# Key and value states of a gated slot attention summed in PSUM and copied by ScalarE, queries in quadrants, the gate ahead of the reciprocal

## The chip, the core and the metric

The kernel runs on one core of a Trainium2 chip. The metric is the device time of one execution in microseconds (us). Before the change it is 1366.8 us, the median of 3 runs (1366.7 to 1366.85). The engines are TensorE (PE, whose weight loads stand in the trace as PEld), VectorE (DVE), ScalarE (ACT), GpSimd (POOL) and SyncE (SP), which issues all DMAs.

## The reference

A block of attention and a feed-forward block, both with layer norm ahead and a residual, over x of 4 x 512 x 512 in fp32. The feed-forward block is not touched. The attention has 16 heads with keys of 64, values of 128 and 64 slots:

```python
z = cumlogsumexp(s, axis=time)                 # s = clip(x @ Ws, -32, 32), 64 slots a head
g = exp(z_previous - z);  p = exp(s - z)
hk = hk * g_t[..., None, :] + k_t[..., None] * p_t[..., None, :]   # step_k, 64 x 64 a head
ok_t = einsum('bhk,bhkm->bhm', q_t, hk)
pv = softmax(ok)                                                    # over the slots
hv = hv * g_t[..., None] + p_t[..., None] * v_t[..., None, :]       # step_v, 64 x 128 a head
ov_t = einsum('bhm,bhmv->bhv', pv_t, hv)
o = rmsnorm(ov) * g_norm_weight * silu(x @ Wg);  x = x + o @ Wo
```

With e = exp(s) and c = its running sum, p and the product of all g reduce to e and 1/c. So both states are plain running sums of k times e, and of e times v, over time, and 1/c is multiplied in afterwards.

## The kernel before

The 16 heads are taken in 8 pairs, and each pair with each of the 4 batches makes a unit: 32 units, numbered u = 0 to 31. A unit is 512 tokens in CH = 4 chunks of P = 128; `a` is the head of the pair. Each engine has its program written out by hand, one `unit` function per engine, and the engines wait for each other by semaphores alone. While unit u does its attention, PE also makes the projections of unit u + 1 (`job`), each of 12 matmuls of 512 columns in a split of fp32 into two parts: ST (slots), KTJ (keys), QT (queries) and VG0 to VG3 (values and gates of one chunk each). They alternate between two PSUM banks `PJ`.

On PE a unit does, in this order:

1. the projection ST of the next unit;
2. L619: the key states. For each of the first three chunks, k (64) by e (64) of both heads, one head in the upper and one in the lower 64 output rows; chunk c is added to the states behind all later chunks, so its matmul has 192, 128 or 64 columns;
3. L632: the part of ok from inside a chunk, 16 matmuls of 64 columns, with the masked scores in `av`; L637: the value sums of three chunks, six matmuls of 128 columns in places of their own (`hv_of`);
4. KTJ; L659: the part of ok from the states, three matmuls 128x128, with `hk` laid out block by block (a block of zeros for the other head);
5. QT, then the output product of an earlier unit (L565 to L570, 24 matmuls), VG0, VG1;
6. L694 (weights of the values), L699 (values from the states), L547 (scores of the next unit), VG2, L711 (values from inside a chunk), VG3.

DVE copies the key states out of PSUM (`key_states`, L1112, two instructions) and adds up the value states (`value_states`, L1122 and L1125). Then it scales ok by c (L1260), does the softmax with ScalarE, and at the end of the unit prepares the next one: `k_turn`, the scan of e (L1073), the reciprocal of the sums (L1076), their transposition in blocks (L1079), the gates of VG0 and VG1 (L1084), the mask of the value weights (L1102), two steps of the fp8 rounding (L1223, L1224), the mask of the scores (L1094), and the gates of VG2 and VG3. PE begins VG2 when the gate of VG0 is done (`wait_drained`), since both use one bank.

SP issues the DMAs in an order of its own and waits in that order. For unit u + 1, `store_c` (the inverse sums to DRAM, behind L1079) stands ahead of `load_k` (k tokens, four DMAs) and `load_c`. The key sums of unit u + 1 wait for `load_k`.

Of the kernel before, what the change touches and what calls it, by code (L numbers as in the profile page):

```python
# [31 lines left out]
P = 128  # L32
# [4 lines left out]
CH = T // P  # L37
# [107 lines left out]
def attention(sb, sem, block, nc, x, Wq, Wk, Wv, Wg, Ws, Wo, gnorm, flat, gate_s, up_s, fp8_scratch, shared, ffn):  # L145
# [16 lines left out]
    hk = sb("hk", [P, CH - 1, P])  # L162
# [30 lines left out]
    ok_of = [T0[:, c * P:(c + 1) * P] for c in range(CH)]  # L193
    hv_of = [T1[:, c * P:(c + 1) * P] for c in range(CH - 1)]
# [11 lines left out]
    s_zero, s_gnh = sem("states_zeroed"), sem("half_gnorm_ready")  # L206
# [67 lines left out]
    def hk_bank(u):  # L274

        return A[0] if u <= FAR + 1 else O[0]
# [33 lines left out]
    def _(sp):  # L310
# [80 lines left out]
        def load_e(nu):  # L391

            sp.wait_ge(s_est, 16 * nu)
            sp.wait_ge(s_hvd, nu)
            load_blocks(e_tok[:, :, :].rearrange("t c m -> t (c m)"), e_dram, s_eld)
# [86 lines left out]
    def _(pe):  # L482
# [55 lines left out]
        def scores(u):  # L538

            pe.wait_ge(s_k, u + 1)  # L540
            pe.wait_ge(s_q, u + 1)
            if u:
                pe.wait_ge(s_oks, u)
# [4 lines left out]
            mm.then_inc(s_a, 1)  # L548

# [15 lines left out]
        def out_product(u, chunks):  # L565

            for c in chunks:
                cols = slice(c * P, (c + 1) * P)
                product3(out_bank(u, c)[:, :], [(oh[:, a, cols], ol[:, a, cols], woh[:, a, :], wol[:, a, :])
                                                for a in range(2)]).then_inc(s_y, 1)  # L570
# [9 lines left out]
        def unit(u, i, last=False, tail=False):  # L580
# [34 lines left out]
            for c in range(CH - 1):  # L615
                for a in range(2):
                    hs, at = slice(64 * a, 64 * (a + 1)), slice(M * a, M * (a + 1))
                    later = CH - 1 - c
                    mm = pe.matmul(hk_bank(u)[hs, c * M:(CH - 1) * M].rearrange("p (s m) -> p s m", m=M),  # L619
                                   k_tok[:, c, at],  # L620
                                   e_tok[:, c, at].rearrange("p (s m) -> p s m", s=1).broadcast_to([P, later, M]),
                                   start=(c == 0), stop=(c == CH - 2), skip_group_check=True)
            mm.then_inc(s_hkd, 1)
# [3 lines left out]
            for c in range(CH):  # L627
                for a in range(2):
                    at = slice(M * a, M * (a + 1))
                    for h in range(2):  # L630
                        ts = slice(64 * h, 64 * (h + 1))
                        pe.matmul(ok_of[c][ts, at], av[par][:, a, c, 0, ts], e_tok[:, c, at],  # L632
                                  start=(c == 0 and a == 0), stop=(c == 0), skip_group_check=True)
            for c in range(CH - 1):
                for a in range(2):
                    hs, at = slice(64 * a, 64 * (a + 1)), slice(M * a, M * (a + 1))
                    mm = pe.matmul(hv_of[c][hs, :], e_tok[:, c, at], av[par][:, a, c, 1, :],  # L637
                                   start=(c == 0), stop=(c == 0), skip_group_check=True)
            mm.then_inc(s_hvd, 1)
# [12 lines left out]
            if first:  # L652
                pe.wait_ge(s_cinv, 1)
                for c in range(CH):
                    mm = pe.transpose(A[1][:, c * P:(c + 1) * P], c_sum[:, c * P:(c + 1) * P], ident[:, :])
                mm.then_inc(s_trc, 1)
            pe.wait_ge(s_hk, 2 * (u + 1))
# [7 lines left out]
            if not last:  # L665
                job(QT, nu, ni)
            if v is None:
                job(VG0, nu, ni)
            else:
                pe.wait_ge(s_oh, 2 * (v + 1))  # L670
                pe.wait_ge(s_ol, 2 * (v + 1))
                if v % B == 0:
                    pe.wait_ge(s_wl, 5 * (v // B) + 5)
                out_product(v, range(CH))
            pe.wait_ge(s_hv, 3 * (u + 1))
# [13 lines left out]
            if v is not None:  # L689
                pe.wait_ge(s_ya, CH * (v + 1))  # L690
            for c in range(CH):
# [77 lines left out]
    def _(act):  # L769
# [88 lines left out]

        def wT_evac(u):

            act.wait_ge(s_trw, near_before(u) + 1)
            if u + 1 < UNITS:
                act.wait_ge(s_est, 16 * (u + 1))
            copy(wT[:, :], T1[:, :]).then_inc(s_wT, 1)

        def unit(u, i, last=False, tail=False):
# [25 lines left out]
            if not last:  # L892
                evac(KTJ, nu, ni)
            if first:
                act.wait_ge(s_trc, 1)
                copy(c_tok, A[1][:, :]).then_inc(s_ctok, 1)
            act.wait_ge(s_sub, u + 1)
            act.activation(p[:, :], p[:, :], ACT.Exp).then_inc(s_exp, 1)
            if last:
                wT_evac(u)  # L900
                ffn.fuse_hi(act, 0, 0)
                ffn.tanh(act, 0, 1)
            if not last:
                evac(QT, nu, ni)
            if u not in W_FAR and product_of(u) is not None and not last:
                wT_evac(u)
# [141 lines left out]
    def _(dve):  # L1048
# [17 lines left out]
        def sums(u, i):  # L1066

            dve.wait_ge(s_e, u + 1)
            if u == 1:
                dve.wait_ge(s_trc, 1)  # L1070
            elif u:
                dve.wait_ge(s_cst, 16 * (u - 1))
            dve.tensor_tensor_scan(c_sum, eT[i % 2][:, :], eT[i % 2][:, :], 0.0, ALU.add,  # L1073
                                   ALU.bypass).then_inc(s_scan, 1)
            dve.wait_ge(s_scan, u + 1)
            dve.reciprocal(c_sum, c_sum).then_inc(s_cinv, 1)  # L1076
            if u:
                dve.wait_ge(s_cinv, u + 1)
                dve.transpose(c_sum, c_sum).then_inc(s_cb, 1)  # L1079
# [17 lines left out]
        def mask_value_weights(u, i):  # L1097

            dve.wait_ge(s_b, u + 1)
            dve.wait_ge(s_hvd, u + 1)  # L1100
# [4 lines left out]
        def key_states(u):  # L1105

            dve.wait_ge(s_hkd, u + 1)
            if u:
                dve.wait_ge(s_ok, u)
            for a in range(2):  # L1110
                rows, cols = slice(64 * a, 64 * (a + 1)), slice(M * a, M * (a + 1))
                dve.tensor_copy(hk[rows, :, cols],  # L1112
                                hk_bank(u)[rows, 0:(CH - 1) * M].rearrange("p (s m) -> p s m", m=M)).then_inc(s_hk, 1)

        def value_states(u):

            dve.wait_ge(s_hvd, u + 1)
            if u:
                dve.wait_ge(s_oi, u)
            for c in range(CH - 1):  # L1120
                if c == 0:
                    st = dve.tensor_copy(hv[:, 0, :], hv_of[0])  # L1122
                else:
                    dve.wait_ge(s_hv, u * 3 + c)
                    st = dve.tensor_tensor(hv[:, c, :], hv_of[c], hv[:, c - 1, :], ALU.add)  # L1125
                st.then_inc(s_hv, 1)
# [7 lines left out]
        def e_turn(nu, ni):  # L1134

            dve.wait_ge(s_e, nu + 1)
            dve.wait_ge(s_hkd, nu)
# [96 lines left out]
        def unit(u, i, last=False, tail=False):  # L1234
# [9 lines left out]
            key_states(u)  # L1244
            if not first:
                out_norm(u - 1)
            value_states(u)
# [9 lines left out]
            else:  # L1257
                dve.wait_ge(s_cld, 16 * BL * u)
                dve.wait_ge(s_kst, 16 * u)
            dve.scalar_tensor_tensor(out=p[:, :], in0=T0[:, :], scalar=SCALE, in1=c_tok,  # L1260
                                     op0=ALU.mult, op1=ALU.mult).then_inc(s_oks, 1)
            dve.wait_ge(s_oks, u + 1)
# [50 lines left out]
            mask_scores(nu, ni)  # L1313
            if tail:
# [14 lines left out]

        dve.memset(hk[:, :, :], 0.0).then_inc(s_zero, 1)  # L1330
# [44 lines left out]
        dve.wait_ge(s_zero, 1)  # L1375
# [155 lines left out]
def feed_forward(block, ffn):  # L1531
# [11 lines left out]
    def _(sp):  # L1543
# [40 lines left out]
        sp.wait_ge(w["e_read"], UNITS)  # L1584
# [203 lines left out]
```

## Time and profile before

| what | value |
|---|---|
| median of 3 runs | 1366.8 us |
| profiled execution, its own time | 1366.91 us |
| its span | 1365.2 us |
| busy: PE, DVE, ACT, POOL | 98%, 80%, 30%, 10% |
| granted TensorE clock, mean | 0.999 |
| chain that ended last | PE 74%, DVE 22%, issue 2% |
| costliest lines on PE | L487, L489, L488: projections and output product |
| costliest line on DVE | L1076 reciprocal, 32 times 3353 ns |

Busy shares count the time in which an engine has an instruction running; the matmuls on PE overlap, so its 98% isn't 98% of its peak. A wait names the instruction that released it. In a timeline row the columns are start, duration, engine, line, operation, written tile <- read tiles, shapes and count, and in brackets the idle time before it. Unit 17 and unit 18 are taken as examples; unit 18's key sums begin at 630.61 us.

### The profile page before, as it was taken

Reading aid. Unit: us, or ns where it says so; the run is one execution under the profiler, and the core shown is the slowest. Engines: PE = TensorE matmul, PEld = TensorE weight load, DVE = VectorE, ACT = ScalarE, POOL = GpSimd, SP = SyncE. Lnnn points to the kernel's source line nnn. Section 1 sums busy time; section 2 is a strip of 40 time slices with the busy share of each in tenths; the row PEclk is TensorE's granted clock in tenths of the full one; section 3 lists DMA queues with packets and bytes.
Section 4 is the critical chain, followed back from the end, with each engine's and each line's share of the span. In section 5 each row is a group of like instructions: output and inputs, shape, how many; then the busy total and the mean of one; then the engine's idle time right before and its main releaser. Section 6 shows DMA issues by size and latency. Waiting matters only on the chain.

```text
span 1365.2 us, 23090 instructions
## 1 busy us (share of the span) xinstructions
PE 1332.2 (98%) x8711; PEld 1112.2 (81%) x8711; DVE 1087.6 (80%) x1708; ACT 410.3 (30%) x1187; POOL 142.1 (10%) x106
## 2 busy tenths in 40 slices
PE   6999999999999999999999999999999999999998
PEld 5788888888888888888888888888888778888886
DVE  8888888888998899889988998899777865545354
ACT  4333323322332233223322332333223333222221
POOL 3001101110120021001100110111100010000000
PEclk9999999999999999999999999999999999999999
DMA  6147556655655565557555755575322530000000
GB/s 185 48 104 171 119 114 144 139 116 109 154 125 116 117 166 124 120 114 171 130 118 117 169 125 117 120 168 118 76 79 43 162 107 1 31 1 31 0 32 31
DMA packets 500554, 144.49 MB, mean 106 GB/s; under 512 B 359648, under 2 KB 491616, under 8 KB 500448
## 3 DMA queue, kind: packets, MB, share of 16 engines
q1 hardware_dynamic: 500448, 143.08, 44.8%
q8 instruction: 67, 1.10, 0.3%
q14 instruction: 39, 0.32, 0.1%
HBM read 85.80 MB, written 57.21 MB: 105 GB/s over the span
## 4 chain that ended last, share of the span: by engine, by line
PE 74%; DVE 22%; issue 2%; ACT 1%; DMA 1%; SPq 0%; POOL 0%; DVEq 0%
PE bank L487 14%; PE bank L489 13%; PE bank L488 13%; PE bank L118 13%; PE bank L1633 6%; DVE cT L1076 4%; PE bank L711 4%; DVE y L1189 2%; PE bank L619 2%; DVE cT L1073 2%; PE bank L632 2%; DVE oT_lo L1052 1%; PE bank L637 1%; PE bank L694 1%; DVE o L1157 1%
## 5 line engine op out<-in xcount | busy, mean ns | idle before, releaser
L487 PE MATMUL bank<-wvg_hi,xT_hi 128*128 128x512 f32 x512 | 205.7, 402 | 12.5 <-DVE g L1084 12.5
L489 PE MATMUL bank<-wvg_hi,xT_lo 128*128 128x512 f32 x512 | 199.8, 390 | 0.0
L488 PE MATMUL bank<-wvg_lo,xT_hi 128*128 128x512 f32 x512 | 199.6, 390 | 0.0
L771 ACT ACTIVATE a_and_v<-bank 128x256 f32<-128x256 f32 x128 | 49.0, 383 | 328.2 <-PE bank L489 328.2
L487 PEld LDWEIGHTS bank<-wvg_hi,xT_hi 128*128 128x128 f32 x512 | 96.2, 188 | 35.5 <-issue 16.1
L489 PEld LDWEIGHTS bank<-wvg_hi,xT_lo 128*128 128x128 f32 x512 | 96.1, 188 | 20.5
L488 PEld LDWEIGHTS bank<-wvg_lo,xT_hi 128*128 128x128 f32 x512 | 96.3, 188 | 17.9
L1076 DVE RECIPROCAL cT<-cT 128x512 f32<-128x512 f32 x32 | 107.3, 3353 | 1.1
L1024 POOL TENSOR_TENSOR rstd<-ssq,neg_half 128x8 f32<-128x8 f32 x32 | 52.4, 1636 | 509.3 <-DVE ssq L1131 509.3
L487 PE MATMUL bank<-wo_hi,oT_hi 128*128 128x512 f32 x256 | 99.9, 390 | 0.0
L489 PE MATMUL bank<-wo_hi,oT_lo 128*128 128x512 f32 x256 | 99.6, 389 | 0.0
L488 PE MATMUL bank<-wo_lo,oT_hi 128*128 128x512 f32 x256 | 99.6, 389 | 0.0
L1189 DVE TENSOR_TENSOR y<-y,bank 128x512 f32<-128x512 f32 x128 | 81.8, 674 | 7.6 <-PE bank L489 7.6
L1499 DVE SCALAR_TENSOR_TENSOR gated<-gated,bank 128x512 f32<-128x512 f32 x48 | 32.9, 685 | 59.0 <-ACT gated L1488 59.0
L1084 DVE SCALAR_TENSOR_TENSOR g<-tanh_half_g,bank 128x256 f32<-128x256 f32 x128 | 52.2, 408 | 31.1 <-ACT tanh_half_g L821 31.1
L1633 PE MATMUL bank<-w_down,fuse_hi 128*128 128x512 f32 x192 | 74.8, 389 | 1.3 <-DVE fuse_lo L1514 1.3
L1633 PE MATMUL bank<-w_down,fuse_lo 128*128 128x512 f32 x192 | 74.7, 389 | 0.0
L856 ACT ACTIVATE bank<-bank 128x128 f32<-128x128 f32 x236 | 62.7, 266 | 30.9 <-DVE o L1166 24.6
L821 ACT ACTIVATE tanh_half_g<-bank 128x256 f32<-128x256 f32 x128 | 48.6, 379 | 72.2 <-DVE g L1084 72.2
L711 PEld LDWEIGHTS bank<-a_and_v 128*128 128x128 f32 x512 | 62.0, 191 | 2.5
L1495 ACT ACTIVATE fuse_hi<-gated 128x512 fp32r<-128x512 f32 x48 | 30.3, 632 | 110.4 <-DVE gated L1508 110.4
L711 PE MATMUL bank<-a_and_v 128*128 128x128 f32 x512 | 62.2, 275 | 0.0
(165 smaller groups left out, 3030.4 us busy)
## 6 DMA issues: line engine op xcount, KB each, us to landing
o_transposed<-o SPq DMA_DIRECT2D x27, 512.0 KB, 3.4
oT_lo<-o_transposed SPq DMA_DIRECT2D x108, 128.0 KB, 3.0
fp_weights<-q SPq DMA_DIRECT2D x28, 318.0 KB, 2.8
e_tokens<-k_tok_then_wT SPq DMA_DIRECT2D x31, 256.0 KB, 2.3
e_tok<-e_tokens SPq DMA_DIRECT2D x124, 64.0 KB, 2.4
c_tokens<-cT SPq DMA_DIRECT2D x31, 256.0 KB, 3.0
cT<-c_tokens SPq DMA_DIRECT2D x124, 64.0 KB, 2.3
w_slots<-p SPq DMA_DIRECT2D x27, 256.0 KB, 2.4
```

The costliest lines, as they stand in the source:

```text
L118: mm = pe.matmul(dst[:, :], w[:, k, at:at + P], part[:, k, bass.ds(b * T, T)], start=(k == 0 and part is xh), stop=(k == KT - 1 and part i ...
L487: pe.matmul(dst, w_hi, m_hi, start=(k == 0), stop=False)
L488: pe.matmul(dst, w_hi, m_lo, start=False, stop=False)
L489: last = pe.matmul(dst, w_lo, m_hi, start=False, stop=(k == n - 1))
L711: mm = pe.matmul(O[a][:, c * P:(c + 1) * P], av[par][:, a, c, 0, :], av[par][:, a, c, 1, :], start=False, stop=(c == CH - 1), skip_group_c ...
L771: return act.activation(dst, src, ACT.Copy)
L856: act.activation(unused, head, ACT.Square, accum_out=ssq[:, 2 * c + a:2 * c + a + 1]).then_inc(s_sq, 1)
L1024: pool.tensor_tensor(rstd[:, :], ssq[:, :], neg_half[:, :], ALU.pow).then_inc(s_rstd, 1)
L1076: dve.reciprocal(c_sum, c_sum).then_inc(s_cinv, 1)
L1084: dve.scalar_tensor_tensor(out=g[i % 2][:, c, :, :].rearrange("p a d -> p (a d)"), in0=th[:, :], scalar=1.0, in1=job_bank(VGS[c], i)[:, 2 ...
L1189: dve.tensor_tensor(y[:, t, :], y[:, t, :], out_bank(u, c)[:, :], ALU.add).then_inc(s_ya, 1)
L1633: mm = pe.matmul(Y[c][:, :], part[f % 4][:, c * P:(c + 1) * P], wd, start=(f == 0 and part is ffn.fh), stop=(f == FT - 1 and part is ffn.fl))
```

## The change

- The key sums become three steps (`key_sums`), each of two matmuls of 64 columns, one per head, that add to one place in PSUM. ScalarE copies that place out behind each step (`key_state`), and PE waits for the copy before it adds the next chunk. `hk` loses its blocks of zeros.
- The value sums become three steps likewise (`value_sums`, `value_state`), spread over the unit: behind the inner part, behind KTJ, and behind QT.
- The inner part of ok and the part from the states are kept in one bank per head (T0 and T1). The part from the states (`qT` by `hk`) becomes 12 matmuls of 64 rows, 64 output rows and 64 columns, in quadrants of the array.
- On DVE `key_states` and `value_states` go, the scaling of ok is two instructions, the gate of VG0 stands ahead of the reciprocal (`invert`), and the transposition of the inverse sums (`c_turn`) stands behind the mask of the scores.
- The semaphores for keys and values count three steps per unit; `load_e` and others wait for the last of the three. The output product waits for the last copy of the value state before the chunk that uses its bank.

The core of the diff:

```diff
+        def key_sums(u, c):
+            if c:
+                pe.wait_ge(s_hk, 3 * u + c)
+            for a in range(2):
+                hs, at = slice(64 * a, 64 * (a + 1)), slice(M * a, M * (a + 1))
+                mm = pe.matmul(state_banks(u)[0][hs, 0:M], k_tok[:, c, at], e_tok[:, c, at], start=(c == 0), stop=True,
+                               skip_group_check=True)
+            mm.then_inc(s_hkd, 1)
+        def value_sums(u, par, c):
+            if c:
+                pe.wait_ge(s_hv, 3 * u + c)
+            for a in range(2):
+                hs, at = slice(64 * a, 64 * (a + 1)), slice(M * a, M * (a + 1))
+                mm = pe.matmul(state_banks(u)[1][hs, 0:DV], e_tok[:, c, at], av[par][:, a, c, 1, :], start=(c == 0), stop=True,
+                               skip_group_check=True)
+            mm.then_inc(s_hvd, 1)
...
-                mm = pe.matmul(ok_of[c], qT[:, c * P:(c + 1) * P], hk[:, c - 1, :],
-                               start=False, stop=True, skip_group_check=True)
+                for a in range(2):
+                    hs = slice(DK * a, DK * (a + 1))
+                    for h in range(2):
+                        ts, ds = slice(64 * h, 64 * (h + 1)), slice(c * P + 64 * h, c * P + 64 * (h + 1))
+                        mm = pe.matmul(ok_of[a][c][ts, :], qT[hs, ds], hk[hs, c - 1, :],
+                                       start=False, stop=True, skip_group_check=True)
...
+        def key_state(u, c):
+            act.wait_ge(s_hkd, 3 * u + c + 1)
+            if u and c == 0:
+                act.wait_ge(s_ok, u)
+            copy(hk[:, c, :], state_banks(u)[0][:, 0:M]).then_inc(s_hk, 1)
+        def value_state(u, c):
+            act.wait_ge(s_hvd, 3 * u + c + 1)
+            if u and c == 0:
+                act.wait_ge(s_oi, u)
+            copy(hv[:, c, :], state_banks(u)[1][:, 0:DV]).then_inc(s_hv, 1)
...
+            for c in range(CH - 1):
+                key_state(u, c)
+            value_state(u, 0)
             if not last:
                 evac(ST, nu, ni)
...
                 gate(0, nu, ni)
+                invert(nu)
                 gate(1, nu, ni)
...
             mask_scores(nu, ni)
+            c_turn(nu)
```

Where the matmuls of a unit stand on PE. This is from the last matmul of ST to the first behind QT, before (`ws`, `wk`, `wq` are the weights of ST, KTJ and QT, `wo` those of the output product):

```order
L489 MATMUL bank<-xT_hi,ws_lo 128x512
L619 MATMUL bank<-e_tok,k_tok_then_wT 64x192 x2
L619 MATMUL bank<-e_tok,k_tok_then_wT 64x128 x2
L619 MATMUL bank<-e_tok,k_tok_then_wT 64x64 x2
L632 MATMUL bank<-e_tok,a_and_v 64x64 x16
L637 MATMUL bank<-a_and_v,e_tok 64x128 x6
L487 MATMUL bank<-xT_hi,wk_hi 128x512
...
L489 MATMUL bank<-xT_hi,wk_lo 128x512
L659 MATMUL bank<-hk,qT 128x128 x3
L487 MATMUL bank<-xT_hi,wq_hi 128x512
```

And the same place in the changed kernel, up to the first matmul of the output product:

```order
L488 MATMUL bank<-xT_hi,ws_lo 128x512
L555 MATMUL bank<-e_tok,k_tok_then_wT 64x64 x2
L566 MATMUL bank<-e_tok,a_and_v 64x64 x12
L555 MATMUL bank<-e_tok,k_tok_then_wT 64x64 x2
L566 MATMUL bank<-e_tok,a_and_v 64x64 x4
L575 MATMUL bank<-a_and_v,e_tok 64x128 x2
L555 MATMUL bank<-e_tok,k_tok_then_wT 64x64 x2
...
L575 MATMUL bank<-a_and_v,e_tok 64x128 x2
L680 MATMUL bank<-hk,qT 64x64 x12
...
L575 MATMUL bank<-a_and_v,e_tok 64x128 x2
L486 MATMUL bank<-wo_hi,oT_hi 128x512
```

The key sums have moved apart around the inner part, and two of the three value steps now stand behind KTJ and behind QT.

On DVE the end of a unit, from `k_turn` to the gate of VG2, stands so before:

```order
L1147 STREAM_TRANSPOSE p<-kT 128x384
L1073 SCALAR_TENSOR_TENSOR cT<-eT 128x512
L1076 RECIPROCAL cT<-cT 128x512
L1079 STREAM_TRANSPOSE cT<-cT 128x512
L1084 SCALAR_TENSOR_TENSOR g<-tanh_half_g,bank 128x256 x2
L1102 TENSOR_TENSOR a_and_v<-bank,tri 128x4x128 x2
L1223 TENSOR_TENSOR q<-q,q8t 128x636
L1224 TENSOR_TENSOR q<-q,q8t 128x636
L1094 TENSOR_TENSOR a_and_v<-bank,tri 128x4x128 x2
L1084 SCALAR_TENSOR_TENSOR g<-tanh_half_g,bank 128x256
```

And so in the changed kernel:

```order
L1172 STREAM_TRANSPOSE p<-kT 128x384
L1116 SCALAR_TENSOR_TENSOR cT<-eT 128x512
L1132 SCALAR_TENSOR_TENSOR g<-tanh_half_g,bank 128x256
L1122 RECIPROCAL cT<-cT 128x512
L1132 SCALAR_TENSOR_TENSOR g<-tanh_half_g,bank 128x256
L1150 TENSOR_TENSOR a_and_v<-bank,tri 128x4x128 x2
L1248 TENSOR_TENSOR q<-q,q8t 128x636
L1249 TENSOR_TENSOR q<-q,q8t 128x636
L1142 TENSOR_TENSOR a_and_v<-bank,tri 128x4x128 x2
L1127 STREAM_TRANSPOSE cT<-cT 128x512
L1132 SCALAR_TENSOR_TENSOR g<-tanh_half_g,bank 128x256
```

The first gate has moved ahead of the reciprocal, the transposition of the sums behind the mask of the scores.

## Rows read from the trace of the kernel before

**Rows 1.** The page, busy time, share of the span and instructions of PE.

```profile
PE 1332.2 (98%) x8711; PEld 1112.2 (81%) x8711; DVE 1087.6 (80%) x1708; ACT 410.3 (30%) x1187; POOL 142.1 (10%) x106
```

**Rows 2.** Waits of PE: instruction <- releaser: us in total, times, longest.

```profile
PE bank L487 <- DVE g L1084: 12.5, 17, 1.5
```

**Rows 3.** Timeline of PE, end of unit 17.

```profile
618.27 0.84 PE L699 MATMUL bank<-hv,k_tok_then_wT 64*128 64x128 f32 x12
618.95 1.06 PE L547 MATMUL bank<-qT,kT 64*128 64x128 f32 x16
620.43 0.47 PE L487 MATMUL bank<-wvg_hi,xT_hi 128*128 128x512 f32 x1 [0.43 <-DVE g L1084]
...
623.28 1.95 PE L711 MATMUL bank<-a_and_v 128*128 128x128 f32 x16
```

**Rows 4.** Timeline of DVE, units 17 and 18.

```profile
603.74 0.69 DVE L1260 SCALAR_TENSOR_TENSOR p<-bank,cT 128x512 f32<-128x512 f32 x1 [0.97 <-PE bank L659]
...
615.88 3.35 DVE L1076 RECIPROCAL cT<-cT 128x512 f32<-128x512 f32 x1
...
619.90 0.38 DVE L1084 SCALAR_TENSOR_TENSOR g<-tanh_half_g,bank 128x256 f32<-128x256 f32 x1
620.74 0.42 DVE L1084 SCALAR_TENSOR_TENSOR g<-tanh_half_g,bank 128x256 f32<-128x256 f32 x1 [0.45 <-ACT tanh_half_g L821]
...
624.86 1.28 DVE L1094 TENSOR_TENSOR a_and_v<-bank,tri 128x512 f32<-128x512 f32 x2
...
636.79 0.68 DVE L1260 SCALAR_TENSOR_TENSOR p<-bank,cT 128x512 f32<-128x512 f32 x1
...
656.45 1.28 DVE L1094 TENSOR_TENSOR a_and_v<-bank,tri 128x512 f32<-128x512 f32 x2
```

**Rows 5.** Timeline of PE, start of unit 18.

```profile
630.29 0.39 PE L489 MATMUL bank<-xT_hi,ws_lo 128*128 128x512 f32 x1
630.61 0.88 PE L619 MATMUL bank<-e_tok,k_tok_then_wT 128*64 128x192 f32 x12
631.31 1.10 PE L632 MATMUL bank<-e_tok,a_and_v 128*64 128x64 f32 x32
632.25 0.83 PE L637 MATMUL bank<-a_and_v,e_tok 128*64 128x128 f32 x12
...
633.34 0.39 PE L488 MATMUL bank<-xT_lo,wk_hi 128*128 128x512 f32 x1
...
635.65 0.39 PE L489 MATMUL bank<-xT_hi,wk_lo 128*128 128x512 f32 x1
...
636.77 0.40 PE L488 MATMUL bank<-xT_lo,wq_hi 128*128 128x512 f32 x1
```

**Rows 6.** Timeline of ACT, unit 18.

```profile
636.07 0.60 ACT L771 ACTIVATE kT<-bank 128x512 f32<-128x512 f32 x1 [2.44 <-PE bank L489]
```

**Rows 7.** Groups of ACT by line and shape: busy us, mean ns, idle before.

```profile
L771 ACT ACTIVATE a_and_v<-bank 128x256 f32<-128x256 f32 x128 | 49.0, 383 | 328.2 <-PE bank L489 328.2
...
L771 ACT ACTIVATE kT<-bank 128x512 f32<-128x512 f32 x32 | 19.1, 598 | 72.3 <-PE bank L489 72.2
```

**Rows 8.** Timeline of SP's DMA issues, unit 17.

```profile
620.52 0.56 SPq L364 DMA_DIRECT2D c_tokens<-cT  x1
621.18 2.04 SPq L370 DMA_DIRECT2D k_tok_then_wT<-k_tokens  x4
```

**Rows 9.** DMAs issued from 600 to 640 us: count, KB each, us to landing.

```profile
stage<-in_L_attn_Wo SPq DMA_DIRECT2D x1, 256.0 KB, 4.1
...
k_tok_then_wT<-k_tokens SPq DMA_DIRECT2D x4, 48.0 KB, 2.3
```

**Rows 10.** Timeline of SP's DMA issues, unit 30.

```profile
1062.04 2.77 SPq L370 DMA_DIRECT2D k_tok_then_wT<-k_tokens  x4
```

**Rows 11.** DMAs issued from 1061 to 1068 us.

```profile
k_tok_then_wT<-k_tokens SPq DMA_DIRECT2D x4, 48.0 KB, 5.6
```

**Rows 12.** Timeline of PE, start of unit 31.

```profile
1072.62 0.88 PE L619 MATMUL bank<-e_tok,k_tok_then_wT 128*64 128x192 f32 x12
```

More of the change, by code:

```diff
@@ L192, in attention @@
     c_sum, c_tok = cT[0][:, :], cT[1][:, :]
-    ok_of = [T0[:, c * P:(c + 1) * P] for c in range(CH)]
-    hv_of = [T1[:, c * P:(c + 1) * P] for c in range(CH - 1)]
+    ok_of = [[t[:, c * M:(c + 1) * M] for c in range(CH)] for t in (T0, T1)]
     s_const = sem("const_ready")
@@ L272, in near_before, with state_banks @@
         return u - far_before(u)
[L274 to L276 removed]
+    def state_banks(u):
+        return A if u <= FAR + 1 else O
     def product_of(u):
@@ L548, in scores, with inner_ok @@
             mm.then_inc(s_a, 1)
+        def key_sums(u, c):
[6 more added lines that the diff above has]
+            mm.then_inc(s_hkd, 1)
+        def inner_ok(par, chunks):
+            for c in chunks:
+                for a in range(2):
+                    at = slice(M * a, M * (a + 1))
+                    for h in range(2):
+                        ts = slice(64 * h, 64 * (h + 1))
+                        pe.matmul(ok_of[a][c][ts, :], av[par][:, a, c, 0, ts], e_tok[:, c, at],
+                                  start=(c == 0), stop=(c == 0), skip_group_check=True)
+        def value_sums(u, par, c):
[6 more added lines that the diff above has]
+            mm.then_inc(s_hvd, 1)
         def out_transposes(u, banks):
@@ L563, in w_transposes, with out_product @@
             mm.then_inc(s_trw, 1)
-        def out_product(u, chunks):
+        def out_product(u, chunks, beside=None):
             for c in chunks:
+                if beside is not None and out_bank(u, c) is state_banks(beside)[1]:
+                    pe.wait_ge(s_hv, (CH - 1) * (beside + 1))
                 cols = slice(c * P, (c + 1) * P)
@@ L614, in unit @@
                     pe.wait_ge(s_bm, 2 * u)
[L615 to L623, printed above, removed]
+            key_sums(u, 0)
             if not first:
@@ L626, in unit @@
             pe.wait_ge(s_v, (u + 1) * CH)
[L627 to L639, printed above, removed]
+            inner_ok(par, range(CH - 1))
+            key_sums(u, 1)
+            inner_ok(par, (CH - 1,))
+            value_sums(u, par, 0)
+            key_sums(u, 2)
             if u > FAR + 1:
@@ L673, in unit @@
                     pe.wait_ge(s_wl, 5 * (v // B) + 5)
-                out_product(v, range(CH))
-            pe.wait_ge(s_hv, 3 * (u + 1))
+                out_product(v, range(CH), u)
             if u not in W_FAR:
@@ L690, in unit @@
                 pe.wait_ge(s_ya, CH * (v + 1))
+            else:
+                pe.wait_ge(s_hv, (CH - 1) * (u + 1))
             for c in range(CH):
@@ L893, in unit @@
                 evac(KTJ, nu, ni)
+            value_state(u, 1)
             if first:
                 act.wait_ge(s_trc, 1)
-                copy(c_tok, A[1][:, :]).then_inc(s_ctok, 1)
+                copy(c_tok, A[0][:, :]).then_inc(s_ctok, 1)
             act.wait_ge(s_sub, u + 1)
@@ L899, in unit @@
             if last:
+                value_state(u, 2)
                 wT_evac(u)
@@ L1103, in mask_value_weights @@
                                   tri4, ALU.mult).then_inc(s_bm, 1)
[L1105 to L1126, printed above, removed]
         def mean_square(u):
@@ L1259, in unit @@
                 dve.wait_ge(s_kst, 16 * u)
-            dve.scalar_tensor_tensor(out=p[:, :], in0=T0[:, :], scalar=SCALE, in1=c_tok,
-                                     op0=ALU.mult, op1=ALU.mult).then_inc(s_oks, 1)
-            dve.wait_ge(s_oks, u + 1)
+            for a in range(2):
+                head = [t.rearrange("p (c a m) -> p c a m", a=2, m=M)[:, :, a, :] for t in (p[:, :], c_tok)]
+                dve.scalar_tensor_tensor(out=head[0], in0=(T0, T1)[a][:, 0:CH * M].rearrange("p (c m) -> p c m", m=M),
+                                         scalar=SCALE, in1=head[1], op0=ALU.mult, op1=ALU.mult).then_inc(s_oks, 1)
+            dve.wait_ge(s_oks, 2 * (u + 1))
             dve.tensor_reduce(mx[:, :], p3, AX.X, ALU.max).then_inc(s_max, 1)
```

36 lines of the change are left out of this document (20 added, 16 removed).

## The prediction

> **What bounds the kernel now.** I read the page first. The span is 1365.2 us, the execution's own time 1366.91, so 1.7 us lie around the span; the median of the runs shown is 1366.8, and I work from 1366.9. PE is busy for 98% of the span [rows 1]. The next view is that of PE's waits: the longest kind is 12.5 us in 17 waits for the gate product on DVE, none over 1.5 [rows 2]. One stands in unit 17, where the projection VG2 begins 0.43 us late [rows 3]. So the kernel is PE's own work plus these waits, and the change is worth what it does to these two. DVE is not the bound: in front of the scaling of the scores it often waits for PE (0.97 us in unit 17), and in unit 18 it is just in time [rows 4]. The state copies that leave DVE stand ahead of that point, so taking them away lengthens that idle time and gives nothing by itself.
>
> **How PE's time is counted.** PE's trace has two matmul records (passes) for each fp32 matmul. I use start to start, since the ends overlap. Regular projections follow each other every 0.23 us (633.34 to 635.65, ten steps) [rows 5]. Half tiles run two at a time: the 16 matmuls of 64 columns at 631.31 take 0.94 us for 32 passes, so 0.059 for a pair of passes [rows 5]; twelve passes of 128 columns on half rows at 618.27 take 0.68, so 0.113 a pair, where the full-tile run at 623.28 takes 1.95 for 16 passes, 0.12 for one [rows 3]. I take 0.11 for a pair of 128 columns.
> Changes of tile shape cost time, and the rows show it. Into column halves: the last ST matmul starts at 630.29, the next regular start would be 630.52, the key sums start at 630.61: 0.09 lost. Their run takes 0.70 where its columns at 0.11 a pair make 0.66: some 0.05 more for the first weights. Together 0.14. Back to full tiles: the value sums would end their six pairs at 632.91, and the second KTJ matmul, at 633.34, stands 0.23 behind an effective start of 633.11: 0.20 lost [rows 5].
> The Trainium skill, TensorEngine Tiling (Array Packing), Key Properties, says that a change of tiling mode drains the engine, while another tile of the same mode doesn't; it speaks against a change that makes two more stretches of small tiles per unit. The rows agree with 0.09 to 0.20 per change.
>
> **Key and value states.** *Stretch one, ST to KTJ.* Before: 630.29 to 633.34, 3.05 us. In the changed order the key sums are 6 matmuls of 64 columns instead of 192, 128 and 64, the inner part keeps its 16, and one chunk of the value sums stays: 0.23 + 0.14 + 22 pairs at 0.059 (1.29) + 2 pairs at 0.11 (0.22) + 0.20 + 0.23 = 2.31, so -0.74.
> Here a wait is new: each key sum waits for ScalarE's copy of the one before. ScalarE began on KTJ 0.42 us after the start of its last matmul (635.65, 636.07), so 0.19 after its 0.23 of columns [rows 5, 6]; for 64 columns that makes 0.24. No copy of 128x64 is in the trace; 256 columns take 383 ns and 512 take 598 [rows 7], a line through them gives 0.22, bounds 0.17 and 0.38. Back to PE it takes 0.15 (the gate begun at 619.90 ends at 620.28, VG2 starts at 620.43) [rows 3, 4]. With the first weights that is 0.63 to 0.66 from the last pair of a key sum. Ahead of the second key sum stand 12 inner matmuls (0.77 with the pair itself): covered. Ahead of the third stand 4 inner matmuls and one value chunk (0.06 + 0.24 + 0.22 = 0.52): a stall of 0.12, bounds 0.05 and 0.3. ScalarE is idle there. Queued behind the copies on it are the exponential and the copy of kT, which waited 2.44 us for PE [rows 6]; no one waits for them.
> *Stretch two, KTJ to QT.* Before: 635.65 to 636.77, 1.12, and no tile change in it. After: one value chunk and 12 quadrant matmuls. No quadrants are in the trace. If four run at once as two halves do now, 24 passes are 6 steps of 0.059, 0.35; if two, 0.70. I take 0.35, since the half tiles show the full factor of two. The step from column halves to quadrants I cost like the one from full tiles, 0.14; bounds 0 and 0.3. Sum: 0.23 + 0.14 + 0.22 + 0.14 + 0.35 + 0.20 + 0.23 = 1.51, so +0.39.
> *Stretch three, behind QT.* The third value chunk stands between two regular projections that had no gap: 0.14 + 0.22 + 0.20 = +0.56. Its copy on ScalarE must be done before the fourth product chunk, some 4 us later; that covers it.
> Per unit -0.74 + 0.12 + 0.39 = -0.23 in all 32, and +0.56 in the 31 that have a QT: -7.4 + 17.4 = +10.0 us on PE.
>
> **Gate ahead of reciprocal.** In unit 17 the reciprocal runs from 615.88 to 619.23, then the transposition, then the first gate at 619.90 [rows 4]. In the new order that gate stands where the reciprocal begins and ends near 616.3, where VG2 wants it at 620.0. The second gate comes at about 619.7, wanted near 625. All 17 waits go: -12.5 us. What is late next on DVE is the mask of the value weights, wanted at 623.28 [rows 3], done near 621.4.
>
> **The inverse sums leave later.** The transposition now stands behind the masking of the scores. That began at 624.86; it loses the 0.45 of idle time ahead of the second gate and 0.67 of the transposition, and gains 0.13, since the scaling of the scores is now two instructions of half the size (I take 0.41 each, as the gates of that size, for 0.69) [rows 4]. So it ends near 625.1 and the transposition near 625.8, against 619.9. On SP the store of these sums stands ahead of the loads of k tokens: 0.66 from the one issue to the other, the last of four issues 1.5 later, 2.3 to landing [rows 8, 9]: 630.3. PE comes to the next key sums at 630.61 - 0.43 + 0.56 + 0.20 (the way out of the quadrants, which DVE's clock doesn't have) = 630.9. So 0.6 us of cover are left in this unit; in unit 18 the mask starts 19.7 us after the scaling and not 21.1 [rows 4], which leaves 2.1. I cost it at nothing in these, and at 1.0 us in the last unit: its loads of k tokens are issued from 1062.04 over 2.8 us behind weight loads and land in 5.6; 3.2 us later that is 1072.9 for the last one, against key sums at 1072.62 - 1.5 (the longest of the waits, which is that unit's) + 0.76 = 1071.9 [rows 2, 10 to 12].
>
> **Sum.** 1366.9 - 12.5 + 10.0 + 1.0 = 1365.4 us.
>
> **Rivals.**
> *Quadrants run two at a time.* For it: a pass of 64 columns comes every 0.029 us on average now, in every tiled run, and if that is a pace per pass and not per tile, 24 passes take 0.70. Against it: two half tiles share PE without loss. It adds 0.35 in 32 units, 11.2 us: 1376.6, slower. It decides from about 0.55 for the twelve.
> The Trainium skill, TensorE: Matmul & The Clock Gate, "Wait — 56ns, not 53.3ns?", has a floor of about 25 ns from start to start however few the columns. By it the twelve take 24 x 25 ns = 0.60, 8 us more than in my sum, so 1373; no row here is below it on average.
> *Changes of shape come cheaper.* If halves and quadrants follow each other without a drain (-0.14 a unit) and the third key sum doesn't stall (-0.12), 8.3 us less: 1357.1, faster. For it: the step between row halves of two kinds at 618.95 costs nothing [rows 3], but that is the same shape. Against it: every change of shape in the rows costs.
> *The k tokens come late.* The loads' landing has 0.6 us of cover in units such as 17, of which there are 7. With 4.1 us to landing, as the load of Wo has [rows 9], PE waits 1.2 in each: 8.4 us, 1373.8, slower. It decides from 2.9 us on.
>
> **Chances.** My sum 0.55, two at a time 0.22, cheaper changes 0.13, late tokens 0.10. The first's own range is 1360 to 1370 (stall 0.05 to 0.3, quadrant change 0 to 0.3); 0.2%, 2.7 us, is about what a measurement here can tell, and of its 0.55 I give 0.18 to faster, 0.29 to no change, 0.08 to slower. With 0.13 from the cheaper changes and 0.30 of the two slow rivals (0.02 of their 0.32 within): faster 0.31, same 0.31, slower 0.38. The range, with both ends of the others: 1357 to 1377.
>
> **What would show it.** The waits of PE for the gate gone; PE's run of quadrants 0.35 or 0.70; the gap ahead of the third key sum near 0.1; behind QT two changes of shape with 0.56 in all; the loads of k tokens issued some 5 us later and the key sums not waiting for them. Wrong would be the forecast if the gate waits are replaced by waits for ScalarE's copies, or if the distance from unit to unit without a wait isn't some 0.3 us longer than before.

## The result and the profile after

The changed kernel takes 1369.08 us (median of 20 runs, 1366.78 to 1371.55), the kernel before in the same rounds 1366.84 (20 runs, 1366.05 to 1368.03): ratio 1.0015, 95% interval 1.0009 to 1.0021. It is slower by 2.2 us: less than the 0.2% of the prediction, but the interval leaves no change out. The forecast was 1365.4 with a range of 1357 to 1377: the time lies inside, 3.7 us above the forecast and on the other side of no change.

The profiled execution took 1369.76 us, its span is 1368.0, 2.8 more than before. The page's line of busy times: PE 10.6 us more, DVE 64 less, ACT 33 more than in [rows 1].

```profile
PE 1342.8 (98%) x9287; PEld 1093.8 (80%) x9287; DVE 1023.2 (75%) x1579; ACT 443.1 (32%) x1379; POOL 139.2 (10%) x106
```

The waits of PE (instruction <- releaser: us in total, times, longest). The 17 waits for the gate [rows 2] are gone. Three kinds are new:

```profile
PE bank L118 <- DMA w_up<-fp_weights: 2.4, 1, 2.4
PE bank L717 <- DMA k_tok_then_wT<-w_slots: 1.9, 2, 1.5
...
PE bank L486 <- ACT hv L794: 1.2, 1, 1.2
```

**The steady unit.** PE's timeline at the start of unit 18 (start, duration, line, tiles, shape, passes), which answers to [rows 5]:

```profile
629.25 0.39 PE L488 MATMUL bank<-xT_hi,ws_lo 128*128 128x512 f32 x1
629.56 0.34 PE L555 MATMUL bank<-e_tok,k_tok_then_wT 128*64 128x64 f32 x4
...
630.43 0.29 PE L555 MATMUL bank<-e_tok,k_tok_then_wT 128*64 128x64 f32 x4
...
630.78 0.39 PE L575 MATMUL bank<-a_and_v,e_tok 128*64 128x128 f32 x4
631.04 0.34 PE L555 MATMUL bank<-e_tok,k_tok_then_wT 128*64 128x64 f32 x4
...
631.64 0.40 PE L487 MATMUL bank<-xT_lo,wk_hi 128*128 128x512 f32 x1
...
633.95 0.39 PE L488 MATMUL bank<-xT_hi,wk_lo 128*128 128x512 f32 x1
634.27 0.44 PE L575 MATMUL bank<-a_and_v,e_tok 128*64 128x128 f32 x4
634.64 0.58 PE L680 MATMUL bank<-hk,qT 64*64 64x64 f32 x24
...
635.49 0.40 PE L487 MATMUL bank<-xT_lo,wq_hi 128*128 128x512 f32 x1
...
637.77 0.39 PE L488 MATMUL bank<-xT_hi,wq_lo 128*128 128x512 f32 x1
638.09 0.44 PE L575 MATMUL bank<-a_and_v,e_tok 128*64 128x128 f32 x4
...
638.80 0.39 PE L487 MATMUL bank<-wo_lo,oT_hi 128*128 128x512 f32 x1
```

Stretch one takes 2.39 us (629.25 to 631.64), forecast 2.43; stretch two 1.54 (633.95 to 635.49), forecast 1.51; stretch three 1.03 (637.77 to 638.80), forecast 1.02. The 24 passes in quadrants take 0.36 from the first start to the last, forecast 0.35. The third key sum (631.04) starts 0.04 late, where a stall of 0.12 was forecast: the two pairs of value sums ahead of it begin at 630.78 and take 0.22.

From the key sums of one unit to those of the next, a unit without a wait took 32.52 us before and takes 32.85 now. For unit 18 these are the steps from 630.61 [rows 5] and from 629.56 to the next unit's key sums, before and after:

```profile
663.13 0.88 PE L619 MATMUL bank<-e_tok,k_tok_then_wT 128*64 128x192 f32 x12
```

```profile
662.41 0.34 PE L555 MATMUL bank<-e_tok,k_tok_then_wT 128*64 128x64 f32 x4
```

**The last unit.** PE's timeline where it begins, beside [rows 12]; the wait in brackets was 0.53 before, for a gate:

```profile
1067.64 0.60 PE L754 MATMUL bank<-ident,q8t 128*128 128x128 f32 x4
1070.60 0.47 PE L118 MATMUL bank<-xT_hi,w_gate 128*128 128x512 f32 x1 [2.35 <-DMA w_up<-fp_weights]
...
1072.28 0.63 PE L118 MATMUL bank<-xT_hi,w_gate 128*128 128x512 f32 x1
1072.71 0.63 PE L118 MATMUL bank<-xT_lo,w_gate 128*128 128x512 f32 x1
1073.27 0.48 PE L555 MATMUL bank<-e_tok,k_tok_then_wT 128*64 128x64 f32 x4
```

The matmuls at 1072.28 and 1072.71 stand 0.43 apart; full tiles of this shape stood 0.23 apart at 629. The windows say why: busy times by engine, then the granted clock, third column from the end.

```profile
1070.00:1071.00 1.00, 0.40 (x2) 0.39 (x3) 1.00 (x2) 0.00 (x0) 0.00 (x0) 1.00 1.18 184
1071.00:1072.00 1.00, 1.00 (x6) 0.80 (x5) 0.08 (x1) 0.00 (x0) 0.00 (x0) 0.89 0.69 109
1072.00:1073.00 1.00, 1.00 (x4) 0.53 (x2) 0.00 (x0) 0.00 (x0) 0.00 (x0) 0.50 0.64 98
...
1075.00:1076.00 1.00, 1.00 (x23) 0.85 (x20) 0.00 (x0) 0.27 (x2) 0.00 (x0) 0.91 1.02 381
1076.00:1077.00 1.00, 1.00 (x9) 0.96 (x9) 0.00 (x0) 0.94 (x4) 0.00 (x0) 1.00 1.04 397
```

After the wait the clock is granted at 0.50, the lower level of 1.2 GHz, from about 1071.8 to 1075.2. Over these windows the missing shares add up to 1.7 us. The kernel before has no such stretch until its last matmuls are done.

The transfer that PE waits for, `w_up` of the first feed-forward weights, stands behind the store of the inverse sums in SP's issues (start, duration, line, tiles), and its row of landing times gives 6.7 us:

```profile
1062.78 0.38 SPq L363 DMA_DIRECT2D c_tokens<-cT  x1
1063.20 0.51 SPq L1574 DMA_DIRECT2D w_gate<-fp_weights  x1
1063.75 0.55 SPq L1574 DMA_DIRECT2D w_up<-fp_weights  x1
1064.40 2.69 SPq L369 DMA_DIRECT2D k_tok_then_wT<-k_tokens  x4
```

```profile
w_up<-fp_weights SPq DMA_DIRECT2D x1, 768.0 KB, 6.7
```

1063.75 + 6.7 = 1070.45, and PE starts at 1070.60. Further on in this unit ScalarE copies the third value sum behind the exponential; first its rows, then PE's second chunk of the output product:

```profile
1081.95 0.63 ACT L939 ACTIVATE p<-p 128x512 f32<-128x512 f32 x1 [2.49 <-DVE p L1290]
1082.49 0.26 ACT L794 ACTIVATE hv<-bank 128x128 f32<-128x128 f32 x1
```

```profile
1082.80 0.50 PE L486 MATMUL bank<-wo_hi,oT_hi 128*128 128x512 f32 x1 [1.17 <-ACT hv L794]
```

### The profile page after: what moved, and what is told of

It is laid out like the page before. It is cut to its first block, busy times and chain, and to the rows that moved or that the text cites. A ratio compares the mean times of both kernels' runs of the same rounds, so it can differ in the third digit from the quotient of the medians.

```text
span 1368.0 us, 24276 instructions
## 1 busy us (share of the span) xinstructions
PE 1342.8 (98%) x9287; PEld 1093.8 (80%) x9287; DVE 1023.2 (75%) x1579; ACT 443.1 (32%) x1379; POOL 139.2 (10%) x106
## 4 chain that ended last, share of the span: by engine, by line
PE 88%; DVE 5%; SPq 3%; DMA 3%; issue 1%; ACT 0%; POOL 0%; DVEq 0%
PE bank L486 18%; PE bank L488 17%; PE bank L487 17%; PE bank L118 13%; PE bank L1658 6%; PE bank L734 4%; PE bank L717 2%; PE bank L566 2%; PE bank L575 2%; PE bank L546 2%; PE bank L722 1%; PE bank L555 1%; SPq L369 1%; PE bank L680 1%; SPq L334 1%
## 5 line engine op out<-in xcount | busy, mean ns | idle before, releaser
L486 PE MATMUL bank<-wo_hi,oT_hi 128*128 128x512 f32 x256 | 103.5, 404 | 1.2 <-ACT hv L794 1.2
L1095 DVE TENSOR_TENSOR oT_lo<-oT_lo,oT_hi 128x512 fp32r<-128x512 f32 x54 | 39.6, 774 | 40.6 <-ACT oT_hi L794 40.5
```

Source lines behind the costliest of these rows:

```text
L486: pe.matmul(dst, w_hi, m_hi, start=(k == 0), stop=False)
```

## Experiments

The theory after the two traces: PE's own work and the gate came out as forecast, and the miss is the later store of the inverse sums, through the transfers queued behind it, and one copy in the last unit. The rival: PE's own work was mis-sized. Ratios are to the kernel before in the same rounds, with the 95% interval; places are named by the kernel's functions.

### e1: VectorE's order alone

```diff
                 gate(0, nu, ni)
+                invert(nu)
                 gate(1, nu, ni)
...
             mask_scores(nu, ni)
+            c_turn(nu)
```
`invert` (the reciprocal) and `c_turn` (the transposition) are cut out of `sums` for this, which had both ahead of the gate.

> The kernel before with only the order on VectorE changed: gate of VG0 ahead of the reciprocal, transposition of the inverse sums behind the mask of the scores. Theory 'later store': the 17 gate waits go (-12.5 us), and the later store of the inverse sums brings new waits at transfers: the first feed-forward weights of the last unit (2.35 us instead of 0.53, with 1.3 us at half the granted clock behind it, as in the changed kernel) and 1 to 2 us in the units that also load weights: 1366.8 - 12.5 + 3.1 + 1.5 = about 1359. Theory 'the waits were worth their sum': 1354.3. Theory 'gate waits are replaced by others on VectorE': 1362 or more.

1369.48 us (11 runs, 1367.01 to 1371.41), 1.0018 [1.0009, 1.0027]. The gate waits are gone, and nothing is gained: 10 us more than the theory said, and 15 more than the sum of the waits removed. Its waits of PE:

```profile
PE bank L694 <- DMA k_tok_then_wT<-w_slots: 7.1, 6, 2.8
PE bank L118 <- DMA w_up<-fp_weights: 4.2, 1, 4.2
```

The mechanism is the expected one and its size was far off: six units wait for the slot weights. Against the trace of e2 below, units 2 to 26 take 8.2 us more in all, and unit 30 takes 5.1. Behind the wait of 4.2 us the clock is at 0.50 as in the changed kernel (1.7 us); behind the 2.75 us ahead of L694 in unit 10 it stays at 1.00.

### e2: the same with the transposition early

```diff
                 gate(0, nu, ni)
                 invert(nu)
+                c_turn(nu)
                 gate(1, nu, ni)
```


> The kernel before with the gate of VG0 ahead of the reciprocal, but the transposition right behind the reciprocal, so the inverse sums leave only one gate (0.7 us) later. Theory 'later store': all of the 12.5 us and no new waits: 1354 to 1355. If the miss came from something else in the gate's new place, 1357 or more.

1353.90 us (4 runs, 1353.19 to 1354.63), 0.9904 [0.9889, 0.9919]. Every wait for a gate but the one of the last unit (0.5) is gone, none for slot weights or w_up came in, and each steady unit takes 32.52. The late store therefore costs e1 15.6 us. This is the fastest version found (e10 equals it), and it has none of the new states.

### e3: the changed kernel with the transposition early

```diff
                 invert(nu)
+                c_turn(nu)
                 gate(1, nu, ni)
...
             mask_scores(nu, ni)
-            c_turn(nu)
```


> The changed kernel with the transposition right behind the reciprocal. Theory 'later store': the wait for the first feed-forward weights falls from 2.35 to about 0.5, the granted clock stays at full behind it (1.3 us), and the waits in the units that load weights go (1 to 2 us): 1369.1 - 1.8 - 1.3 - 1.5 = about 1364.5. Rival 'PE's own work was mis-sized': no change, 1369.

1365.24 us (11 runs, 1364.92 to 1366.03), 0.9988 [0.9979, 0.9997]. No run overlaps with those of the changed kernel: 3.8 us less, and a spread of 1.1 instead of 4.8. PE's waits for slot weights and for w_up are gone, the clock stays at 1.00 to the last matmul. The rival falls. The chain shows in unit 22, where weights of the next pair are loaded. First SP in the changed kernel, then in e3, whose PE reaches this unit's key sums 0.22 us later:

```profile
755.66 0.38 SPq L363 DMA_DIRECT2D c_tokens<-cT  x1
...
760.37 0.49 SPq L325 DMA_DIRECT2D stage<-in_L_attn_Ws  x1
...
772.53 0.43 SPq L325 DMA_DIRECT2D stage<-in_L_attn_Wk  x1
773.01 0.51 SPq L363 DMA_DIRECT2D e_tokens<-k_tok_then_wT  x1
...
778.47 2.13 SPq L369 DMA_DIRECT2D k_tok_then_wT<-w_slots  x4
```

```profile
751.45 0.59 SPq L363 DMA_DIRECT2D c_tokens<-cT  x1
...
756.37 0.49 SPq L325 DMA_DIRECT2D stage<-in_L_attn_Ws  x1
...
766.29 0.43 SPq L325 DMA_DIRECT2D stage<-in_L_attn_Wk  x1
769.75 0.38 SPq L363 DMA_DIRECT2D e_tokens<-k_tok_then_wT  x1
...
774.85 2.08 SPq L369 DMA_DIRECT2D k_tok_then_wT<-w_slots  x4
```

In e3 the Wk load is out at 766.3, and SP issues nothing until the store of e at 769.75. With the store of the inverse sums 4.2 us later, SP is still issuing weight loads at 772.5; the store of e leaves 3.3 us later, and behind it in the queue the load of the slot weights 3.6 later. ScalarE's split of Ws is late as well and holds VectorE up: it scales the scores at 767.86 and not at 766.90. PE then waits 1.5 us at L717.

### e6: the states alone, VectorE's order as before

```diff
+                invert(nu)
+                c_turn(nu)
                 gate(0, nu, ni)
-                invert(nu)
                 gate(1, nu, ni)
...
             mask_scores(nu, ni)
-            c_turn(nu)
```


> The changed kernel with VectorE's old order (reciprocal, transposition, gate of VG0): the states alone. If the parts add up: 1366.8 + 10.3 + 1.2 (last value copy) = 1378. If PE's longer way from the queries to VG2 (0.56 behind QT, 0.2 out of the quadrants) and VectorE's missing copies cover the gate waits (mean 0.74 each), these shrink to 1 to 3 us by themselves: about 1368, as slow as the changed kernel, so that the gate's place then is worth little.

1374.59 us (5 runs), 1.0056 [1.0042, 1.0069], between the two. The waits for the gate shrink, but not to 1 to 3 us:

```profile
PE bank L486 <- DVE g L1132: 8.9, 11, 1.4
```

That is 3.6 less than [rows 2], and 1366.84 + 10.0 + 1.4 (e9) - 3.6 gives 1374.6.

### e4: the first feed-forward weights ahead of the last store

```diff
-        store_c(UNITS - 1)
         sp.wait_ge(w["projected"], JOBS * (UNITS - 1) + STEADY_JOBS.index(QT) + 1)
         load_gate_up(0)
+        store_c(UNITS - 1)
```


> The changed kernel with one pair swapped in SyncE's queue: the first feed-forward weights ahead of the last store of the inverse sums. Theory: the wait of 2.35 us in the last unit falls back to about 0.5 and the granted clock stays at full behind it: -1.8 - 1.3, 1366.0. If only the wait counts, -1.8: 1367.3. If the k tokens of the last unit come late instead, nothing is gained: 1368 to 1369.

1367.53 us (11 runs, 1365.53 to 1374.49), 1.0009 [0.9997, 1.0021]. By the trace the theory holds for its place: no wait for w_up, the clock at 1.00 there, and from the gate product to the key sums 1.99 us and not 2.67. The median fell by 1.6 where 3.1 were expected, and by the times alone this can't be told from the wait without the clock. The spread is wide for the other reason: the profiled execution (1371.6) waits 2.6 us for slot weights in unit 26, with the clock at 0.50 behind it, and that unit takes 37.2 us.

### e5 and e9: the last value copy ahead of the exponential

```diff
+            if last:
+                value_state(u, 2)
             act.wait_ge(s_sub, u + 1)
             act.activation(p[:, :], p[:, :], ACT.Exp).then_inc(s_exp, 1)
             if last:
-                value_state(u, 2)
                 wT_evac(u)
```

In the changed kernel (e5):

> The changed kernel with the last unit's third copy of the value sums ahead of the exponential on ScalarE. Theory: PE's wait of 1.2 us ahead of the second product chunk goes: 1367.9. Rival: the chunk was not on the path to the end, no change, 1369.1.

With the early transposition besides (e9):

> The changed kernel with the transposition right behind the reciprocal and, besides, the last unit's third copy of the value sums ahead of the exponential on ScalarE. The runs without the late store lie closer together, so that the last copy can be told now. Theory 'the wait for the last copy is on the path to the end': PE's way from the output product to the next gate product falls from 7.4 us to 5.9, as in the run with the late store, and the time from 1365.2 to 1363.8. Rival 'given back later in the tail': 1365.2.

e5: 1369.80 us (11 runs, 1367.9 to 1371.2), 1.0018 [1.0009, 1.0027]: inconclusive, the spread of the late store hides it. e9: 1363.86 (11 runs, 1363.25 to 1365.07), 0.9976 [0.9967, 0.9985], 1.4 less than e3. In both traces PE's way from the output product to the next gate product is 5.93 us, with the copy behind the exponential 7.4. The wait was on the path to the end.

### e7 and e8: the third value sum behind the quadrants

```diff
             mm.then_inc(s_ok, 1)
+            value_sums(u, par, 2)
...
                 job(QT, nu, ni)
-            value_sums(u, par, 2)
```

Its copy stands ahead of the exponential then, in all units. In the changed kernel (e7), and with the early transposition besides (e8):

> The changed kernel with the third step of the value sums right behind the quadrants and not behind QT, which takes two changes of shape out of 31 units. Behind QT 0.56 us go; ahead of QT 0.22 for the columns and 0.14 for one more change come in, and a stall for the second copy of 0.1 to 0.3 (0.64 round trip against 0.49 of quadrants). Theory 'the stretch behind QT costs mostly its changes of shape': 0 to 0.1 us less a unit, 1366 to 1369. Rival 'changes cost nothing, the columns cost': 3 to 6 us slower by the stall, 1372 to 1375.

> The changed kernel with the transposition right behind the reciprocal and the third step of the value sums behind the quadrants: the two together. If both theories hold, 1364.5 and up to 3 us less, 1361 to 1364.5, faster than before the change, and slower than the old states with the early gate (1354 to 1355).

e7: 1372.18 us (6 runs, 1369.49 to 1373.28), 1.0035 [1.0023, 1.0047]; e8: 1365.39 (11 runs), 0.9986 [0.9977, 0.9995]. A steady unit takes 32.71, so 0.14 less, somewhat more than expected. But every fourth unit takes 33.6: there ScalarE splits weights of the next pair ahead of the second copy, and PE waits for it, which the expectation did not have. So e8 only equals e3, although its last copy is no longer behind the exponential. Its wait:

```profile
PE bank L575 <- ACT hv L794: 6.5, 7, 0.9
```

### e11: all weight loads ahead of the store

```diff
+            if i == 1:
+                load_skq(pair, 0)
+                load_vg(pair)
             store_c(u + 1)
             load_k(u + 1)
             load_c(u + 1)
-            if i == 1:
-                load_skq(pair, 0)
-                load_vg(pair)
```
The swap of e4 is in it too.

> The changed kernel, transposition late as in it, but in SyncE's queue all weight loads that stood behind a store of the inverse sums now stand ahead of it: Ws, Wv and Wg in the units that have them, and the first feed-forward weights in the last unit. Theory 'the later store costs through what is queued behind it': the waits for the slot weights and for the feed-forward weights go, and the time is that with the early transposition, 1365 to 1366, with runs as close together. Rival 'the stores and loads of the inverse sums or of the k tokens themselves are late': 1367.5 (what moving the feed-forward weights alone gave) to 1369.

1371.50 us (7 runs, 1369.61 to 1372.77), 1.0032 [1.0020, 1.0043]. Not as expected. The waits for slot weights and w_up go, but the k tokens, now behind the weights, are late in eight units:

```profile
PE bank L555 <- DMA k_tok_then_wT<-k_tokens: 5.7, 8, 1.3
```

So neither order tried here mends the late store: e4 mends the last unit alone, and with all weights ahead the tokens come late. The earlier store mends both. An order with the k tokens, too, ahead of the store was not run; by the kernel `load_k` doesn't wait for the store.

### e10: of the states, the key sums alone

Early gate and early transposition as in e2; keys in three steps copied by ScalarE into the blocks of `hk`, the rest old.

```diff
+            key_sums(u, 0)
...
+            inner_ok(par, range(CH - 1))
+            key_sums(u, 1)
+            inner_ok(par, (CH - 1,))
+            value_parts(par, (0, 1))
+            key_sums(u, 2)
+            value_parts(par, (2,)).then_inc(s_hvd, 1)
```


> The kernel before with the early gate and the early transposition, and of the states only the key sums changed: three steps of 64 columns copied by ScalarE, two copies a step into the blocks of hk; the part of ok from the states stays in three matmuls 128x128, the value sums stay as six matmuls side by side and VectorE adds them up. So no change of shape is added. Six matmuls of 64 columns instead of 192, 128 and 64: 0.31 less a unit by the rates of the prediction, and a stall of 0 to 0.15 for the copies: 5 to 10 us less than 1353.9, 1344 to 1349. Rival 'the copies' way back costs what the columns save': 1353 to 1355.

1354.06 us (4 runs, 1353.97 to 1354.19), 0.9904 [0.9889, 0.9920], equal to e2. A steady unit takes 32.40, only 0.12 less than in e2, and every fourth 33.11 with a wait for weights that VectorE splits. In its unit 18 the second and third key sums take 0.17 each, where two pairs at the rate of the prediction make 0.12, and they start 0.03 and 0.06 behind the end of the matmuls ahead of them:

```profile
624.53 0.87 PE L567 MATMUL bank<-e_tok,a_and_v 128*64 128x64 f32 x24
625.26 0.34 PE L556 MATMUL bank<-e_tok,k_tok_then_wT 128*64 128x64 f32 x4
625.43 0.40 PE L567 MATMUL bank<-e_tok,a_and_v 128*64 128x64 f32 x8
...
626.16 0.34 PE L556 MATMUL bank<-e_tok,k_tok_then_wT 128*64 128x64 f32 x4
626.33 0.39 PE L575 MATMUL bank<-a_and_v,e_tok 128*64 128x128 f32 x4
```

That is 0.19 in all, which leaves 0.12 of the 0.31 expected in a unit. What every fourth unit loses takes these again.

### e12: the price of a wait by itself

On top of the edit of e2:

```diff
-        load_gate_up(0)
         load_k(UNITS - 1)
+        load_gate_up(0)
         load_c(UNITS - 1)
```


> The disputed cost by itself: the kernel before with the early gate and the early transposition (1353.9), and in SyncE's queue of the last unit the first feed-forward weights behind the loads of k tokens, so 2.9 us later. Nothing else is touched, no state and no store. Theory 'a wait there costs its length and a stretch at half the granted clock': a wait of about 2.4 us for w_up instead of 0.5, then 3 to 4 us at a clock of 0.50, so 1.9 and 1.7 more: 1357.5. Rival 'only its length': 1355.8 with the clock at 1.00. If the weights land early enough all the same, 1354.

1357.67 us (5 runs, 1355.75 to 1359.47), 0.9929 [0.9916, 0.9943], 3.8 more than e2. The wait is 3.14 and not 2.4, so 2.6 more than in e2:

```profile
1059.74 0.73 PE L118 MATMUL bank<-xT_hi,w_gate 128*128 128x512 f32 x1 [3.14 <-DMA w_up<-fp_weights]
```

Behind it the clock is at 0.50 and the missing shares sum to 1.7 us again; from the gate product to the key sums PE takes 3.59 us, in e2 2.02: 1.6 lost to the clock. The profiled execution took 1357.67, that of e2 1354.09: 3.6 for a wait that is 2.6 longer. A wait there costs more than its length.

## Why the prediction was wrong

Medians in us; the turn is the transposition of the inverse sums, the last copy that of the last unit's value sums.

| states | turn and reciprocal ahead of the gate | gate first, turn late | gate first, turn early | and last copy first |
|---|---|---|---|---|
| old | 1366.84 (before) | 1369.48 (e1) | 1353.90 (e2) | |
| new | 1374.59 (e6) | 1369.08 (after) | 1365.24 (e3) | 1363.86 (e9) |

**Right: the gate.** -12.5 forecast, -12.9 measured (before to e2). With the new states the gate is worth 9.4 (e6 to e3), since these take 3.6 out of its waits by themselves.

**Right: PE's own work.** +10.0 forecast, +10.0 measured (e2 to e9, 1363.86 - 1353.90). Each stretch of the unit is within 0.04 us. That the totals agree to a tenth is in part chance: by the spans of the two profiled executions it is 9.7, and while a steady unit is 0.33 longer as forecast, the first two are 0.36 longer and units 28 to 30 only 0.1 to 0.2. The first rival is out: four quadrants run at once. Of the second, the changes of shape cost what the rows of before said; only its missing stall came true in part (0.04, not 0.12). The Trainium skill, TensorE: Matmul & The Clock Gate, "Wait — 56ns, not 53.3ns?", has about 25 ns from start to start as a floor; the 24 passes, whose starts lie within 0.36 us, are 16 ns apart on average, so for passes in quadrants the measurement decides against it. The Trainium skill, TensorEngine Tiling (Array Packing), Key Properties, says that a change of tiling mode drains the engine. The detour behind QT agrees, with 0.57 us for 0.22 of columns; how much of the difference is the drain and how much the first weights, no run here separates.

**Wrong: "The inverse sums leave later", priced at 1.0 us.** This step failed and decided the sign. It measures 3.8 (after to e3), and not where the prediction put it. The step followed the k tokens alone, and PE waits for none of them in the changed kernel. The 1.0 us that it put on those of the last unit did not show: their loads leave 2.4 us later there (1064.40 against 1062.04), not 3.2, a number that the prediction gives without its working; the last lands at 1071.5, and PE, held up by another wait, comes to the key sums at 1073.27. Without that wait (2.35 instead of 0.53) and its slow stretch (2.67 instead of 1.99) it would have come near 1070.8, an estimate from these numbers, so some 0.7 of the forecast wait lay hidden behind the other. The step didn't follow what else is queued behind the store on SP, though the prediction itself read that queue in unit 30 [rows 10], "behind weight loads". In the last unit the first feed-forward weights left 2.4 us later than before, while PE came to them 1.9 us earlier: a wait of 2.35 instead of 0.53, and 1.7 at half clock (the window rows; e12 shows this price alone). In the units with loads for the next pair the whole queue slips until the slot weights are late (e3). The third rival had the right store and the wrong transfer; in e11, with the weights out of the way, its wait does come.

**Wrong: "that covers it", of the third value copy.** It holds in the 31 units with a QT. The last has none, its copy was queued behind an exponential, and that costs 1.4 (e3 to e9). "No one waits for them", of what is queued behind the copies on ScalarE, held in the changed kernel; e7 shows how near that was.

The sum as measured: 1353.9 + 10.0 + 1.4 + 3.8 = 1369.1. That e3 takes 1365.24, close to the forecast of 1365.4, is chance: it has the 1.4 of the last copy where the forecast had 1.0 for the store.

**Open in part: why the old states pay more.** The same late store costs 15.6 us with the old states (e1 to e2) and 3.8 with the new ones, though SP issues it about as far ahead of the next key sums in both (median of units 2 to 26: 5.6 and 5.7 us; before 10.4). The traces show more room with the new states. In the seven units with weight loads (2, 6, to 26) the slot weights land 1.8 us ahead of PE's use of them in e2 and 2.5 ahead in e3 (medians): PE comes to them 0.35 later behind the key sums (20.03 and 19.68), and the store of e leaves 0.37 earlier (8.59 and 8.96). The late store moves their landing back by 2.6 (e2 to e1) and by 2.3 (e3 to the changed kernel), so past PE with the old states and about level with it with the new ones. In the last unit w_up is issued at the same place in both, 28.6 and 28.8 us behind the key sums of unit 30, but took 8.6 us to land in e1 and 6.7 in the changed kernel; why is not shown.

How much of the 3.8 is the last unit, and how much the units with weight loads, differs from run to run. In the profiled executions of the changed kernel and e3 the difference is 4.7: 2.5 in unit 30, 0.8 behind it, and 2.0 in units 2 and 22, less 0.6 elsewhere. In that of e4 units 22 and 26 alone take 1.0 and 4.3 more.

## What to carry to other kernels

When a store moves back in an in-order queue, list everything behind it up to the first idle stretch of that queue, not only its own readers, and check it in the units that carry extra loads and in the last one. A wait moved off an engine is worth its full length only if nothing else was pushed back to remove it: here the same gate gave 12.9 us with the transposition early and less than nothing with it late. An addition on the bounding engine can be forecast to a few hundredths of a microsecond a unit from start-to-start times in the trace before; the ends of the program need a sum of their own.

## What was not expected of the hardware

- Waits of PE of 2.35 us (after) to 4.2 (e1) ahead of L118, and of 2.6 in unit 26 of e4, were each followed by a granted clock of 0.50 with 1.7 us missing in all; a wait of 2.75 ahead of L694 (e1) was not.
- Two matmuls of 64 columns in column halves took 0.12 us where they followed the tiles ahead without a gap (the second key sum of the changed kernel, 630.43 to 630.55), and 0.17 where they started only 0.03 and 0.06 late (e10).
